# Even column counts in the scatter matmuls: two columns of ones in the first convolution and relation layer, none in the second

## The edit

In the first convolution and the first relation layer the moving operand has `HC` = 194 columns, both columns of ones, in place of 193. In the second layers it has 192. The second convolution already used the kept degrees; the second relation layer now uses reciprocals that the first layer keeps in a new buffer `k.inv`, and its finish has 3 steps in place of 6.

```diff
--- before.py
+++ after.py
@@ -155,6 +155,7 @@
 def allocate_relations(nc, ctx, k):
     sb = lambda n, s, d: ctx.enter_context(nc.sbuf_tensor(n, s, d))
     k.hp = sb("hp", [P, W, NREL, HC], BF16)
+    k.inv = sb("inv", [P, W, NREL], F32)
 
 
 def prepare(nc, k, x, src, dst, edge_type, node_vec1):
@@ -655,6 +656,7 @@
         block = ctx.enter_context(nc.Block())
         GRP = [(b, min(8, W - b)) for b in range(0, W, 8)]
         NG = len(GRP)
+        COLS = HC if first else 3 * D
 
         def windows(eng, body):
 
@@ -704,7 +706,7 @@
                     if g == 0:
                         pe.wait_ge(read, w + 1)
                     for b in range(cuts[g], cuts[g + 1]):
-                        pe.matmul(by_dst[u][:, 0:3 * D + 1], panel[u][:, b, :], k.parts[:, b, 0, 0:3 * D + 1],
+                        pe.matmul(by_dst[u][:, 0:COLS], panel[u][:, b, :], k.parts[:, b, 0, 0:COLS],
                                   start=(b == 0), stop=(b == W - 1))
                 if first:
                     pe.wait_ge(copied, (w + 1) * NG + 2)
@@ -1744,7 +1746,7 @@
                                ACT.Copy).then_inc(kept, 1)
 
 
-def relation_sums(nc, k, name):
+def relation_sums(nc, k, first, name):
 
 
 
@@ -1757,7 +1759,8 @@
         packed = [sb(f"packed{u}", [P, W, P], U16) for u in range(2)]
         bits = [sb(f"bits{r}", [P, W, P], U16) for r in range(NREL)]
         count = [b[:, :, :].bitcast(BF16) for b in bits]
-        inv = sb("inv", [P, NREL], F32)
+        over = sb("inv", [P, NREL], F32)
+        COLS = HC if first else 3 * D
         prod = sb("prod", [P, NREL, 3 * D], F32)
         red = sb("red", [P, D], F32)
         ps = [ctx.enter_context(nc.psum_tensor(f"{name}_ps{u}", [P, 4 * CUT], F32)) for u in range(2)]
@@ -1805,16 +1808,18 @@
                 own.at(begun)
                 wait_alone(v, used, w * NREL + 2 * NREL, passed[0])
                 sums = ps[u][:, :].rearrange("p (r c) -> p r c", r=NREL)
-                own.do(v.tensor_scalar(inv[:, :], sums[:, :, 3 * D], 1.0, None, ALU.max))
-                own.do(v.reciprocal(inv[:, :], inv[:, :]))
-                own.do(v.tensor_scalar(inv[:, :], inv[:, :], k.whole[:, 0:1], None, ALU.mult))
+                inv = k.inv[:, ds(w, 1), :].rearrange("p a r -> p (a r)")
+                if first:
+                    own.do(v.tensor_scalar(over[:, :], sums[:, :, 3 * D], 1.0, None, ALU.max))
+                    own.do(v.reciprocal(over[:, :], over[:, :]))
+                    own.do(v.tensor_scalar(inv, over[:, :], k.whole[:, 0:1], None, ALU.mult))
                 own.do(v.tensor_tensor(prod[:, :, :], sums[:, :, 0:3 * D],
-                                       inv[:, :].unsqueeze(2).broadcast_to([P, NREL, 3 * D]), ALU.mult))
+                                       inv.unsqueeze(2).broadcast_to([P, NREL, 3 * D]), ALU.mult))
                 v.sem_inc(freed, 1)
                 own.do(v.tensor_reduce(red[:, :], prod[:, :, :].rearrange("p r (a d) -> p d (r a)", a=3), AX.X, ALU.add))
                 z = k.z[:, ds(w, 1), :].rearrange("p a d -> p (a d)")
                 own.did(v.tensor_tensor(z, z, red[:, :], ALU.add))
-            FINISH = 6
+            FINISH = 6 if first else 3
 
             def window(w, u):
                 wait_alone(v, packed_in[u], (w - u) * 8 + 16, passed[0])
@@ -1846,8 +1851,8 @@
                 for r in range(NREL):
                     made(pe, w, r, 2)
                     for b in range(W):
-                        last = pe.matmul(ps[u][:, r * 2 * P:r * 2 * P + 3 * D + 1], count[r][:, b, :],
-                                         k.hp[:, b, r, 0:3 * D + 1], start=(b == 0), stop=(b == W - 1),
+                        last = pe.matmul(ps[u][:, r * 2 * P:r * 2 * P + COLS], count[r][:, b, :],
+                                         k.hp[:, b, r, 0:COLS], start=(b == 0), stop=(b == W - 1),
                                          skip_group_check=True)
                     last.then_inc(used, 1)
             windows(pe, window)
@@ -2021,7 +2026,7 @@
             for n in range(2):
                 turn_nodes(nc, k, k.z if n else k.x, ACT.Copy, f"r{n}t")
                 relation_features(nc, k, weight[n], root[n], bias[n], n == 0, f"r{n}f")
-                relation_sums(nc, k, f"r{n}s")
+                relation_sums(nc, k, n == 0, f"r{n}s")
                 relation_rest(nc, k, f"r{n}e")
             add_and_norm(nc, k, 1.0, "n3")
         store_nodes(nc, k, out)
```

## The program it belongs to

```python
# block 1, twice: sums over neighbours, scaled by the degree
agg = x + segment_sum(x[src], tgt);  h = norm * agg @ W      # norm = max(degree, 1) ** -0.5
# block 4, twice: mean over the neighbours of each type
h = einsum('nd,rdf->rnf', x, W)
cnt = segment_sum(ones, dst * 8 + edge_type)                 # the same in both layers
agg = segment_sum(h[edge_type, src] / clip(cnt, 1), dst)
x = agg + x @ W_root + b
```

## The kernel as it stood

| what | value |
|---|---|
| time, median of 3 runs | 5511.68 us (5506.94 to 5514.25) |
| the profiled execution's own time | 5511.28 us |
| its span in the profile | 5509.6 us |
| TensorE matmul busy | 3854.9 us, 70% |
| VectorE busy | 3861.6 us, 70% |
| ScalarE busy | 2078.9 us, 38% |
| first convolution sums, 780 to 962 us: TensorE busy | 156.75 us |
| second convolution sums, 1000 to 1160 us: TensorE busy | 121.47 us |
| first relation sums, 4497 to 4934 us: TensorE, VectorE busy | 422.55, 376.99 us |
| second relation sums, 5031 to 5470 us: TensorE, VectorE busy | 423.13, 378.44 us |

### Profiler output for the unedited kernel

The page is one execution under the profiler, slowest core; times in us unless marked ns, Lnnn a source line. Parts: engine busy times, 40 slices in busy tenths (PEclk is TensorE's granted clock), DMA queues, the critical chain, the costliest instruction groups (busy, mean ns, idle before and its releaser), DMA issues. The chain is left out here.

```text
span 5509.6 us, 107131 instructions
## 1 busy us (share of the span) xinstructions
PE 3854.9 (70%) x31278; PEld 2925.4 (53%) x31283; DVE 3861.6 (70%) x9964; ACT 2078.9 (38%) x2842; POOL 1418.6 (26%) x1703
## 2 busy tenths in 40 slices
PE   4666668743444554444545699998999879988997
PEld 2222248643444444444444455554555559986996
DVE  7999967656565556566563377774777778877887
ACT  2433334000111111111111256654556657765785
POOL 0000000006777777777777100000000000000000
PEclk8999989865555555555555699997999969997998
DMA  1111125532222222222212122211222121102111
GB/s 39 59 67 64 59 102 219 215 114 57 59 60 59 54 60 60 58 60 59 60 47 50 40 70 71 71 54 45 70 71 71 42 74 47 48 30 79 48 48 30
DMA packets 235224, 370.68 MB, mean 67 GB/s; under 512 B 169839, under 2 KB 175973, under 8 KB 235142
## 3 DMA queue, kind: packets, MB, share of 16 engines
q1 hardware_dynamic: 190006, 264.11, 14.8%
q0 software_dynamic: 41536, 85.08, 6.0%
q10 hardware_dynamic: 3600, 20.48, 0.9%
HBM read 292.58 MB, written 76.99 MB: 67 GB/s over the span
## 5 line engine op out<-in xcount | busy, mean ns | idle before, releaser
L1069 POOL DMA_INDIRECT en_got<-edge_q,en_now x1296 | 1306.1, 1008 | 409.2 <-issue 324.4
L1258 PE MATMUL en_t<-ident,en_got 128*128 128x128 f32 x1296 | 361.2, 434 | 959.4 <-DVE en_got L1152 959.4
L1296 ACT ACTIVATE en_hid<-en_t 128x512 f32<-128x512 f32 x324 | 193.5, 597 | 1651.0 <-DMA en_got<-edge_q,en_now 1409.4
L1258 PEld LDWEIGHTS en_t<-ident,en_got 128*128 128x128 f32 x1296 | 231.6, 217 | 1037.8 <-DVE en_got L1152 1037.8
L1266 PEld LDWEIGHTS en_o<-en_w2s,en_hid 128*128 128x128 f32 x2592 | 582.7, 333 | 0.0
L1266 PE MATMUL en_o<-en_w2s,en_hid 128*128 128x64 f32 x2592 | 577.4, 411 | 0.0
L1152 DVE TENSOR_TENSOR en_got<-en_got,p (+1 forms) x324 | 224.4, 693 | 496.3 <-ACTq L1290 463.6
L456 PE MATMUL cnt_ps<-cnt_hot_l,cnt_hot_k 128*128 128x400 bf16 x1600 | 360.2, 357 | 193.1 <-DVE cnt_hot_l L421 177.2
L1849 PE MATMUL r1s_ps<-hp,r1s_bits 128*128 128x193 bf16 x5000 | 423.1, 248 | 26.5 <-DVE r1s_bits L1802 13.6
L1849 PE MATMUL r0s_ps<-hp,r0s_bits 128*128 128x193 bf16 x5000 | 422.6, 247 | 26.5 <-DVE r0s_bits L1802 13.5
L1849 PEld LDWEIGHTS r1s_ps<-hp,r1s_bits 128*128 128x128 bf16 x5000 | 417.8, 98 | 31.8 <-issue 31.4
(11 more groups left out here) (389 smaller groups left out, 7399.8 us busy)
## 6 DMA issues: line engine op xcount, KB each, us to landing
en_got<-edge_q,en_now POOLq DMA_INDIRECT x1296
count_panels<-cnt_panel SPq DMA_DIRECT2D x25, 800.0 KB, 3.4
type_panels<-cnt_panel SPq DMA_DIRECT2D x25, 800.0 KB, 4.8
c0s_panel<-count_panels SPq DMA_DIRECT2D x25, 800.0 KB, 4.3
count_rows<-c0s_rows ACTq DMA_DIRECT2D x25, 800.0 KB, 3.5
c1s_panel<-count_panels SPq DMA_DIRECT2D x25, 800.0 KB, 6.0
c1s_rows<-count_rows SPq DMA_DIRECT2D x25, 800.0 KB, 7.5
en_raw<-count_panels SPq DMA_DIRECT2D x25, 800.0 KB
```

The lines of the kernel that those rows point to most:

```text
L1069: pool.indirect_dma_start(out=got[:, i, j, :], out_offset=None, in_=k.q[:, :], in_offset=bass.IndirectOffsetOnAxis(ap=now[i][:, j:j + 1], ...
L1258: last = pe.transpose(tps[i % 2][:, j * P:(j + 1) * P], got[:, i, j, :], k.ident[:, :])
L1296: act.activation(hid[i % 2][:, :], tps[i % 2][:, :], ACT.Relu).then_inc(lined, 1)
```

## Timing with the edit

The edit hardly moved the run time (-0.3%).

The changed kernel takes 5491.28 us (median of 9 runs, 5485.05 to 5498.66) against 5507.01 us for the kernel before on the same chip (9 runs). The ratio is 0.997, with a 95% interval of 0.9961 to 0.9979: between 12 and 21 us faster. The profiled execution's span fell from 5509.6 to 5494.6 us, by 15.0. The experiments further on are compared with 19 other runs of the kernel before, at 5501.45 us.

The account below looks back on a forecast made before the run. The prediction took TensorE to set the pace in the two relation sums, the only stages long enough to matter. It summed -13.4 - 2.1 + 1.1 = -14.4 us, about 5497 us, and predicted 5496 us, range 5476 to 5502.

Parts of the forecast that it names:

- TensorE's waits for relation 4 go, -13.4 us: Second relation layer: TensorE's 0.56 us wait per window for relation 4's counts disappears, 24 x 0.56 = 13.4 us.
- 0.11 us to spare: Second relation layer: 0.71 us less VectorE work against a 0.56 us wait, TensorE arriving 0.04 us sooner.
- Kept reciprocals cost nothing: First relation layer: no cost of keeping reciprocals was counted, only the added column's 2.1 us, partly given back.
- A column more and a column less cancel: Relation sums: about 0.42 ns per column, 2.1 us over 5000 matmuls, gained in the first layer, lost in the second.
- a price of an odd count: Relation sums: 193 columns might cost extra for being odd, at most about 12 us per layer; not counted on.
- The forecast for the second layer's columns: Second relation sums: one column less saves about 0.42 ns per matmul, 2.1 us over 5000 matmuls.
- ScalarE's conversions have slack and do not take the wait's place: Second relation layer: ScalarE's conversions have more slack and should not replace the vanished wait; no time was added.
- 15.5 were forecast: Second relation layer's gain: 13.4 us from the vanished wait and 2.1 us from one column less.
- 1.1 were forecast: First relation layer's loss: 2.1 us for the added column, with 1 us given back by a wait shrinking 0.04 us per window.

## Looking back

### Why the prediction was right

**The main cause: VectorE's finish became shorter in the second relation layer.** The loop that sets the time of a window runs from TensorE's end of a window through VectorE's finish of it (the small steps on the reciprocals, then product, reduction and addition), the cuts of types 4 and 5 and the conversion of type 4's counts, and TensorE's 100 matmuls of relations 4 to 7 (a relation is the sum of one edge type). Keeping the reciprocals took three small steps out of that loop, 0.71 us per window. Read from the traces piece by piece, the loop adds up to the time between windows in the second layer:

| piece of the loop, median over the windows | before | after |
|---|---|---|
| start of the window's last matmul to the finish's first step | 0.40 us | 0.48 us |
| the three small steps | 0.71 us | none |
| VectorE's other work, up to TensorE's next start | 8.04 us | 8.05 us |
| the 100 matmuls of relations 4 to 7 | 8.25 us | 8.17 us |
| sum, and the time from window to window as measured | 17.40 us | 16.70 us |

Over 24 windows the 0.70 us make 16.7 us.

With the kept reciprocals and the old 193 columns the second layer took 420.8 us in place of 436.5, and the kernel was 13 us faster (ratio 0.9976, 0.9966 to 0.9985). With the new columns and three small steps run again there, their result unused, it took 435.9 us, and the kernel was no faster (ratio 1.0007, 0.9998 to 1.0016). Of the layer's 17.7 us, 1.0 lies in its first window, where TensorE came to full clock sooner (19.07 us before, 18.05 after) and which no run ties to the change. Of the 16.7 us in the other 24, 14.8 come from the kept reciprocals (measured with 193 columns) and 1.8 from the columns once the loop is shorter.

**The steps of the forecast, one by one.**

- *TensorE's waits for relation 4 go, -13.4 us.* Right in mechanism. As the profile lists them, 13.6 us of waits became none. But the step that said they disappear with 0.11 us to spare was wrong: TensorE still stops for 0.19 us in each window. So 0.54 us per window was gained, 24 x 0.54 = 13.0 us, and the forecast of 24 x 0.56 came near it by luck: the stop was 0.17 us longer than it had taken it to be, and 0.19 us of it stayed. The idle time of 0.56 us on the matmul rows had understated the stop. Start to start it was 813 ns against 83 within a chain, a stop of 0.73 us, because a matmul's record goes on for 247 ns after its start. The weight loads showed the pause better: 0.76 us idle before, 0.23 us after. The Trainium skill, page "Perfetto Trace Analysis", section "Identifying the Most-Contended Engine", says that the busy share of matmuls is a poor measure of how close TensorE is to its best, because matmuls are pipelined, and points to the share of the weight loads, beside the arithmetic done. The trace agrees: in the second layer after the change matmuls were busy for 418.3 of 418.8 us, though TensorE stopped for 24 x 0.19 = 4.6 of them, and weight loads for 413.2. Weight loads have their limit too: with 193 columns and kept reciprocals, where the stop was 0.11 us, their timeline showed no pause.
- *Kept reciprocals cost nothing.* The prediction didn't name a cost; there is one. In every run that used the kept buffer, one step of VectorE started later in each window, the first one that writes or reads the buffer where the loop's counter says: by 0.10 us behind another small step, and by 0.08 us where it is the first step of the finish (0.48 us after the start of the window's last matmul, against 0.40). In the first layer, which gained nothing from keeping, that is 24 x 0.10 = 2.4 us, and the stage took 438.2 us in place of 435.8. With 194 columns and no kept buffer it took 435.7.
- *A column more and a column less cancel.* This step failed. 193 columns already cost what 194 do, 83.3 ns from start to start, so the first layer paid nothing for its extra column, while the second fell by a whole pair to 82.5 ns. The forecast had named this, a price of an odd count, as a possible further gain and not counted on it; the price is one column, and the six clocks that it saw above the count of 194 are there at 192 and 196 as well. The predicted sum was near the truth because the loop gave half of that pair back: 200 matmuls a window are faster by 0.8 ns, but the 100 of relations 0 to 3 only reach the stop earlier, and just the 100 behind it shorten the window, 24 x 100 x 0.8 ns = 1.9 us. The forecast for the second layer's columns was 2.1 us, the measured share 1.8.
- *ScalarE's conversions have slack and do not take the wait's place.* Right: after the change no wait on ScalarE stands in the second layer but the one at its start, and from start to start the matmuls pass from relation to relation, but for relation 4, in 82 to 85 ns.

**The sum closes.** The stop in the second layer, per window, was 0.73 us. Less 0.71 for the three steps and plus 0.08 for the kept buffer it should be 0.10 us; with 193 columns it measured 0.195 - 0.083 = 0.11. With 192 columns TensorE arrives 100 x 0.8 ns = 0.08 us earlier, which makes 0.18; it measured 0.272 - 0.082 = 0.19. With the three steps put back the kept buffer costs 0.10, the sum is 0.73 + 0.10 + 0.08 = 0.91, and it measured 0.989 - 0.082 = 0.91. With 196 columns it is 0.10 - 0.08 = 0.02, and it measured 0.115 - 0.084 = 0.03.

All in all -17.7 us in the second relation layer and +2.4 us in the first make -15.3 us; the spans differ by 15.0 us and the medians by 15.7. The forecast was -14.4 us before rounding. That it came so near is in part luck: the second layer gained 17.7 us where 15.5 were forecast, 1.0 of it in its first window, and the first layer lost 2.4 us where 1.1 were forecast, for a reason that was not in the sum.

That the delay of 0.10 us comes from addressing the buffer by the loop's counter is read from where it stands: on the step that writes the buffer in the first layer, and on the one that reads it in the second. Three intervals bear on it. In the first layer the product reads the buffer right behind the step that wrote it and starts 0.27 us after that step, as before the change, so the delay is paid once per window. The addition to `z` at the end of a finish is addressed by the counter too; it stands behind the long reduction and starts 0.15 us after its end, as the reduction does after the product, so no delay shows there. A fixed address was not tried, so this cause is not shown.

### What to carry to other kernels

Look for the loop that closes over two engines: a small step on the engine that seems to have time left costs its full length if the next piece of work for the busy engine stands behind it. Inside such a loop, making the busy engine faster counts only for the work behind the wait; what it saves ahead of the wait becomes waiting. Measure a stop of TensorE from start to start, since the idle time on the matmul rows leaves out what hides behind the record's modelled end, 0.16 us here. The weight loads show a stop better, but listed nothing for one of 0.11 us.

### What the runs showed of the hardware

Matmuls of bf16 with 128 x 128 weights, at full granted clock (1.00, 2.4 GHz), were spaced 82.5 ns at 192 columns, 83.3 ns at 193 and at 194, and 84.2 ns at 195 and at 196, each with a new weight load before it: columns come in pairs.

The Trainium skill, page "TensorE: Matmul & The Clock Gate", section "Back-to-back issue gap", gives N / 2.4 + 2.5 ns for an isolated warm matmul of N columns. By it 192, 194 and 196 columns would take 82.5, 83.3 and 84.2 ns, which the runs meet within 0.1 ns. The section says that this formula does not hold for a stream with a weight load before every matmul; here it does. By it 193 would lie 0.4 ns under 194, and here the runs differ: both measured 83.33 ns, in four layers each.
